# A transformer tower on one core: a bias row added by DMA, a norm written in place, and products of a zero tile in TensorE's pauses

## The chip, the core and the metric

One core of a Trainium2 chip. Its engines are TensorE (PE, with its weight loads as PEld), VectorE (DVE), ScalarE (ACT), GpSimd (POOL) and SyncE (SP), which issues most of the DMAs. The metric is the device time of one execution in microseconds.

## What is computed

16 sequences of 256 tokens, 128 features, float32. Three blocks follow one another:

```python
# block 1 (token block)
h = emb[x];  x1 = h + pos_enc
attn = softmax((x1@Wq+bq) @ (x1@Wk+bk).T / sqrt(512));  x2 = (attn @ (x1@Wv+bv)) @ Wo + bo
x3 = global_layernorm(x1 + x2)              # mean and variance over everything
x4 = relu(x3@W1+b1) @ W2 + b2
h  = global_layernorm(x3 + x4)
# block 2 (attention two), on n = layernorm(h) of each row
probs = softmax(masked(q @ k.T), axis=1) / sqrt(128)
h = h + n + probs @ v
# block 3 (last stage), on m = layernorm(h) of each row
g = mean over tokens of gate(m)             # 8 gates for each sequence
W1m = W1 + sum_e g_e tv_W1[e];  W2m, b1m, b2m likewise   # merged weights for each sequence
res = m + relu(m @ W1m.T + b1m) @ W2m.T + b2m
out = h + layernorm(res) * lng + lnb
```

## The kernel before

Every engine has a program of its own, fully unrolled, and semaphores tie them. The work goes by sequence b (16 of them, NB) in software pipelines: `pipeline(engine, [(stage, lag), ...], NB)` issues, in slot i, each listed stage for sequence i - lag, in the order of the list. A stage waits with `wait_ge` on counters; an engine does its program strictly in order, so a wait holds all that stands behind it on that engine.

In order of time: the tables are loaded and prepared; attention one for each sequence; the first global norm, for which DVE gathers statistics (`global_std(0, ...)`) and PE averages them over partitions in two tiny products (`partition_mean(0, 0)` and `(0, 1)`, L522), while POOL takes the root; the feed-forward part of block 1 in eight chunks of 512 tokens (`hidden_b`, `project_b`, L533 to L552; on DVE `relu_b`, L988 and L991); the second global norm, the same way (`partition_mean(1, 0)` and `(1, 1)`).

Attention two is one pipeline on all engines. For sequence b: ACT's norm_h makes hT, PE's turn_h (lag 1, L582) turns it, DVE takes the row statistics, POOL the root (rstd_h, L1256 and L1259), DVE's shift_h (L1042) makes the shift in two instructions of one column each, ACT normalizes, DVE's add_hn (L1048) keeps h + n and so frees turn_h(b + 2); PE's turn_n, project (L605, L607), logits (L614 to L620) and read (L627 to L629) follow, with DVE's column_max (L1058), ACT's exponentials and DVE's scale_v (L1076, writes vp_s). Then the second row norm: residual_c, statistics, POOL's rstd_h2 (L1263, L1266), DVE's norm_m (lag 8, L1097), which writes the two-buffer tile x13_s and so waits until PE's turn_m (L597) and POOL's keep_m have read it. POOL's keep_m (L1277) copies it into the kept x13 (all 16 sequences); POOL's add_bias_row (lag 9, L1272) adds the row lnb to the kept res2. PE's gate (lag 10, L635) sums up the gates.

In the tail of that pipeline (slots 16 and later) PE also merges weights for the first 8 sequences, chunks 0 to 7 (`merge_w1`, L649; IN_TAIL says in which slot), DVE moves them out of PSUM (`merged`, L1125), and POOL makes the low parts of six of the eight weight tiles of tv_W2 (`split_more`, split_tv2(2) to (7), L1242). After the tail: the second gates (`gates_pe(1, ...)`), chunk 8 of the merge (BEFORE_BIASES = 1), the merged biases, chunks 9 to 15, then `merge_w2` for chunks 16 to 31, behind one wait for all eight splits. DVE writes the merged b2 row, SP stores it to DRAM, and POOL adds it to all of x13 with four accumulating DMAs (L1286). The last stage is a pipeline over the sequences: ACT rounds, POOL's split_d (L1293, L1295) makes low parts, PE's hidden (L707 to L709) and project_out (L721), DVE's residual_d, center (L1169) and finish (L1178, adds res2), SP stores. DVE's residual_d waits for the DMAs into x13, and for add_bias_row.

The zero-tile products of the change go into PSUM banks that nothing reads before they are written anew.

## Time and profile before

| what | us |
|---|---|
| median of 3 runs (lowest, highest) | 298.28 (296.80, 298.54) |
| the profiled execution | 299.39 |
| its span, first to last instruction | 297.6 |
| busy in the span: PE, PEld | 267.0 (90%), 239.3 (80%) |
| busy in the span: DVE, ACT, POOL | 238.6 (80%), 162.8 (55%), 158.5 (53%) |
| mean granted TensorE clock, as a share of full | 0.956 |

A share is a mean over stages whose limits differ; the rows below are read stage by stage. Times in the rows are microseconds from the span's start. In a timeline, like instructions that follow each other stand in one row with their count (x2), and brackets give the idle time of the engine before it and what ended it. Durations of matmuls overlap, since they are pipelined: the pace is the difference of their starts. PEclk is the granted clock, 1.00 for 2.4 GHz and 0.50 for 1.2 GHz.

### The profile page before, as it was taken

The numbers are of one execution on the slowest core, as the hardware profiler recorded it, in microseconds if no ns is written. First come the engines' busy times: TensorE is split into PE (matmuls) and PEld (weight loads), VectorE is DVE, ScalarE is ACT, GpSimd is POOL, SyncE is SP. The second block draws the span as 40 slices with busy tenths as digits, with TensorE's granted clock in tenths as the row PEclk, the third lists the DMA queues.
The fourth block names the chain that finished last, engine by engine and source line by source line (L and its number), as shares of the span: only waits on it lengthen the run. The fifth ranks groups of instructions, "written<-read, shape, count | busy, mean of one in ns | idle before, by whom it ended". The sixth has DMA issues, their size and how long they took to land. (4 is left out here: it accounts for less than half of the span.)

```text
span 297.6 us, 5983 instructions
## 1 busy us (share of the span) xinstructions
PE 267.0 (90%) x1784; PEld 239.3 (80%) x1784; DVE 238.6 (80%) x735; ACT 162.8 (55%) x451; POOL 158.5 (53%) x228
## 2 busy tenths in 40 slices
PE   5999999979999996279999999787899999999990
PEld 4899999967777784167889888677799999999990
DVE  2898888967568767356999999996769839999985
ACT  2155555762646537357789996652300487776640
POOL 2432236114766746232456676766522586888862
PEclk9999999997999999559999999997999999999998
DMA  7994000000000000000000000000019401111111
GB/s 201 391 424 193 2 1 0 3 0 2 0 0 1 2 2 0 0 0 2 1 2 2 0 4 0 3 1 0 2 10 178 99 2 35 38 36 39 36 55 54
DMA packets 7200, 13.56 MB, mean 46 GB/s; under 512 B 600, under 2 KB 5368, under 8 KB 6784
## 3 DMA queue, kind: packets, MB, share of 16 engines
q1 hardware_dynamic: 6592, 11.08, 10.6%
q0 software_dynamic: 576, 2.10, 4.0%
q8 instruction: 15, 0.25, 0.4%
q14 instruction: 17, 0.14, 0.1%
HBM read 11.06 MB, written 2.11 MB: 44 GB/s over the span
## 5 line engine op out<-in xcount | busy, mean ns | idle before, releaser
L852 ACT ACTIVATE z_all<-bank,b1m 128x256 f32<-128x256 f32 x64 | 25.1, 476 | 17.5 <-PE bank L709 17.5
L1194 POOL TENSOR_SCALAR onehot<-z_all,res 128x256 fp32r<-128x256 int32 x16 | 14.8, 927 | 32.8 <-PE bank L472 27.8
L721 PE MATMUL bank<-w2m,z_all 128*128 128x128 f32 x256 | 31.0, 275 | 0.0
L721 PEld LDWEIGHTS bank<-w2m,z_all 128*128 128x128 f32 x256 | 29.9, 192 | 0.0
L1233 POOL TENSOR_TENSOR hid_lo<-hid_act,hid_hi 128x512 fp32r<-128x512 f32 x16 | 20.7, 1298 | 16.2 <-ACT hid_hi L776 14.8
L1178 DVE SCALAR_TENSOR_TENSOR prob<-qk_s,rs,res 128x128 f32<-128x128 f32 x32 | 25.3, 829 | 1.1 <-DVE qk_s L1169 0.7
L1295 POOL TENSOR_TENSOR x_lo<-w1m,x_hi 128x512 fp32r<-128x512 f32 x16 | 21.0, 1310 | 0.0
L750 ACT ACTIVATE probT<-bank 128x512 f32<-128x512 f32 x16 | 9.6, 597 | 19.4 <-PE bank L490 19.4
L988 DVE TENSOR_SCALAR hid_hi<-bank,nbvec 128x512 fp32r<-128x512 f32 x16 | 12.0, 748 | 10.1 <-PE bank L552 9.7
L707 PE MATMUL bank<-w_hi,x_hi 128*128 128x256 f32 x64 | 19.4, 304 | 0.3 <-POOL x_lo L1295 0.2
L776 ACT ACTIVATE hid_hi<-hid_act 128x512 fp32r<-128x512 f32 x16 | 10.1, 632 | 16.0 <-PE bank L552 15.9
L742 ACT ACTIVATE prob<-bank,nmax 128x256 f32<-128x256 f32 x32 | 14.8, 472 | 7.3 <-DVE nmax L912 7.2
L605 PE MATMUL bank<-nT,attn_in 128*128 128x256 f32 x64 | 18.1, 408 | 0.0
L708 PE MATMUL bank<-w_hi,x_lo 128*128 128x256 f32 x64 | 18.0, 281 | 0.0
L709 PE MATMUL bank<-w_lo,x_hi 128*128 128x256 f32 x64 | 18.0, 281 | 0.0
L1256 POOL TENSOR_SCALAR ve<-mv 128x2 f32<-128x2 f32 x16 | 3.6, 223 | 26.8 <-DVE mv L1027 18.9
L499 PE MATMUL bank<-w1m,probT 128*128 128x128 f32 x128 | 17.0, 276 | 0.7 <-DVE x_s L926 0.7
L649 PE MATMUL bank<-gdiag,tv 128*128 128x128 f32 x128 | 16.6, 286 | 1.1 <-DVE gdiag L1109 1.1
L649 PEld LDWEIGHTS bank<-gdiag,tv 128*128 128x128 f32 x128 | 16.0, 201 | 1.7 <-DVE gdiag L1109 1.2
L1293 POOL TENSOR_TENSOR w_lo<-mT,w_hi 128x256 fp32r<-128x256 f32 x16 | 11.7, 731 | 10.2 <-ACT w_hi L845 10.2
L845 ACT ACTIVATE w_hi<-mT 128x256 fp32r<-128x256 f32 x16 | 6.9, 431 | 18.2 <-DVE w2m L1125 16.4
L481 PE MATMUL bank<-qk_s 128*128 128x256 f32 x64 | 16.6, 381 | 0.0
(227 smaller groups left out, 934.2 us busy)
## 6 DMA issues: line engine op xcount, KB each, us to landing
tv<-in_tv_W SPq DMA_DIRECT2D x2, 2048.0 KB, 16.9
x<-b_rows POOLq DMA_DIRECT2D x4, 512.0 KB, 9.3
out<-prob SPq DMA_DIRECT2D x16, 128.0 KB, 1.8
z_all<-in_x SPq DMA_DIRECT2D x1, 1024.0 KB, 8.9
later_in<-in_later SPq DMA_DIRECT2D x1, 647.0 KB
z_all<-in_x SPq DMA_DIRECT2D x2, 256.0 KB, 4.8
z_all<-in_x SPq DMA_DIRECT2D x1, 512.0 KB, 6.9
res<-in_ffn SPq DMA_DIRECT2D x1, 512.0 KB, 9.8
```

Source lines behind the costliest of these rows:

```text
L481: mm = pe.matmul(s_b[u][:, q * T:(q + 1) * T], qk_s[:, u, 0, q * P:(q + 1) * P], qk_s[:, u, 1, :], start=True, stop=True)
L499: mm = pe.matmul(av_b[:, q * P:(q + 1) * P], probT[:, u, k, q * P:(q + 1) * P], xv_all[:, b, k * T + P:k * T + 2 * P], start=(k == 0), sto ...
L605: pe.matmul(qk_b[:, k * T:(k + 1) * T], aw[:, k, :], nT[:, u, :], start=True, stop=True)
L649: mm = pe.matmul(bank[merge_bank(c)][:, j * P:(j + 1) * P], tv1[:, blk + j, :], gdiag[:, 8 * g:8 * g + 8, :].rearrange("p b x -> p (b x)") ...
L707: pe.matmul(dst, w1b_hi[:, u, w], mTb_hi[:, u, :], start=True, stop=False)
L708: pe.matmul(dst, w1b_lo[:, u, w], mTb_hi[:, u, :], start=False, stop=False)
L709: mm = pe.matmul(dst, w1b_hi[:, u, w], mTb_lo[:, u, :], start=False, stop=True)
L721: mm = pe.matmul(o_b[u][:, k * P:(k + 1) * P], hid2[:, u, f, k * P:(k + 1) * P], w2m[:, b, f, :], start=(f == 0), stop=(f == FCH - 1))
L852: act.activation(hid2[:, u, f, :], bank[2 * u + f // 2][:, f % 2 * T:(f % 2 + 1) * T], ACT.Relu, bias=b1m[:, f, b:b + 1]).then_inc(relu2_a ...
L1178: ins = dve.scalar_tensor_tensor(o_s[:, u, k * P:(k + 1) * P], ln_s[:, u, k * P:(k + 1) * P], rs1[:, u, k:k + 1], res2[:, b, k * P:(k + 1) ...
L1233: pool.tensor_tensor(hid_lo[:, f, :], hid_act[:, k, :], hid_hi[:, f, :].bitcast(F32), ALU.subtract).then_inc(lo_pool, 1)
L1295: pool.tensor_tensor(w1b_lo[:, u, :], w1m[:, b, :], w1b_hi[:, u, :].bitcast(F32), ALU.subtract).then_inc(split_ready, 1)
```

## The change

Four things change.

1. A bf16 tile of zeros, `warm` (128 x 256), is set by DVE at the start. `keep_warm(where, n)` issues 2n products of it into a bank, each with 256 columns: 10 at the start, 6 ahead of partition_mean(0, 1), 18, 6 and 22 around the two partition means of the second norm, and 6 in turn_h for 0 < b < 8, behind its two waits and ahead of its transposes. Nothing reads them.
2. The row lnb is not added by POOL (add_bias_row goes). SP stores it to DRAM as 8 rows once it is ready (bparts_dve 2), and POOL adds it to res2 with four accumulating DMAs, issued after those into x13. DVE's finish waits for them (hlb_added); residual_d no longer waits for add_bias_row.
3. norm_m writes x13 itself; keep_m and the two waits for x13_s go, and turn_m reads x13.
4. POOL's splits 2 to 7 leave the tail: 2 and 3 come after POOL's pipeline, 4 to 7 between the two sets of DMAs, and merge_w2 waits for each split when it first needs it. Chunk 8 of the merge goes behind the biases (BEFORE_BIASES = 0). shift_h becomes one instruction.

```diff
--- before.py
+++ after.py
@@ -197,6 +197,7 @@
         b2_dram = nc.dram_tensor("b2_rows", [NB, 2, D], F32, kind="Internal").ap()
+        lnb_dram = nc.dram_tensor("lnb_rows", [8, D], F32, kind="Internal").ap()
         hid2 = z_all[:, NB * D:2 * NB * D].rearrange("p (u f t) -> p u f t", u=2, f=4)
@@ -222,6 +223,7 @@
         nhalf = sb("nhalf", [P, 4])
+        warm = sb("warm", [P, T], BF16)
@@ -309,20 +311,21 @@
 ...
+        warm_set = sem("warm_set")
+        b2_written, lnb_written = sem("b2_written"), sem("lnb_written")
+        hlb_added = [sem(f"hlb_added{q}") for q in range(4)]
@@ -358,7 +361,7 @@
-        BEFORE_BIASES = 1
+        BEFORE_BIASES = 0
@@ -420,6 +423,8 @@
+            sp.wait_ge(bparts_dve, 2)
+            sp.dma_start(lnb_dram, lng[0:8, 1, :]).then_inc(lnb_written, 16)
             sp.wait_ge(biases_ready, 2)
@@ -434,6 +439,12 @@
+            def keep_warm(where, n):
+                for _ in range(2 * n):
+                    pe.matmul(where[:, 0:T], warm[:, 0:P], warm[:], start=True, stop=True)
+            pe.wait_ge(warm_set, 1)
+            keep_warm(bank[7], 5)
             pe.wait_ge(ld_tok, 16)
@@ -552,6 +563,7 @@
+            keep_warm(bank[6], 3)
             partition_mean(0, 1)
@@ -568,8 +580,11 @@
             pipeline(pe, [(hidden_b, 0), (project_b, 1)], NCH)
+            keep_warm(bank[2], 9)
             partition_mean(1, 0)
+            keep_warm(bank[2], 3)
             partition_mean(1, 1)
+            keep_warm(bank[2], 11)
             pe.wait_ge(ld_attn, 16 * 2)
@@ -578,6 +593,8 @@
                 after(pe, hn_ready, b - 1)
+                if isinstance(b, int) and 0 < b < 8:
+                    keep_warm(bank[7], 3)
                 for k in range(2):
@@ -594,7 +611,7 @@
                 for k in range(2):
-                    mm = pe.transpose(t_b[:, T + k * P:T + (k + 1) * P], x13_s[:, u, k * P:(k + 1) * P], ident)
+                    mm = pe.transpose(t_b[:, T + k * P:T + (k + 1) * P], x13[:, b, k * P:(k + 1) * P], ident)
                 mm.then_inc(m_turned, 1)
@@ -656,6 +673,8 @@
                     dc, f = divmod(2 * (c - 16) + j, FCH)
+                    if f == 0:
+                        pe.wait_ge(tv2_split, dc + 1)
                     dst, w = bank[merge_bank(c)][:, j * T:(j + 1) * T], slice(f * P, (f + 1) * P)
@@ -687,7 +706,6 @@
             pe.wait_ge(mT_ready, NB)
-            pe.wait_ge(tv2_split, 8)
             pe.wait_ge(gdiag_split, 2)
@@ -861,6 +879,7 @@
+            dve.memset(warm[:], 0.0).then_inc(warm_set, 1)
             dve.wait_ge(ld_tok2, 16)
@@ -1038,10 +1057,8 @@
                 after(dve, n_ready, b - 1)
-                for k in range(2):
-                    ins = dve.tensor_scalar(nm1[:, u, k:k + 1], mv1[:, u, k, 0:1], rs1[:, u, k:k + 1], -1.0,
-                                            mult, mult)
-                ins.then_inc(shift1_ready, 1)
+                dve.scalar_tensor_tensor(nm1[:, u, :], mv1[:, u, :, 0], -1.0, rs1[:, u, :],
+                                         mult, mult).then_inc(shift1_ready, 1)
@@ -1091,10 +1108,8 @@
                 after(dve, rstd2_ready, b + 1)
-                after(dve, m_turned, b - 1)
-                after(dve, m_kept, b - 1)
-                for k in range(2):
-                    ins = dve.tensor_scalar(x13_s[:, u, k * P:(k + 1) * P], res2[:, b, k * P:(k + 1) * P],
+                for k in range(2):
+                    ins = dve.tensor_scalar(x13[:, b, k * P:(k + 1) * P], res2[:, b, k * P:(k + 1) * P],
                                             mv2[:, u, k, 0:1], rs2[:, u, k:k + 1], sub, mult)
@@ -1152,7 +1167,6 @@
                 dve.wait_ge(mb_added[b // 4], 16)
-                dve.wait_ge(hlb_ready, b + 1)
                 after(dve, out_ready, b + 1)
@@ -1174,6 +1188,7 @@
                 after(dve, stored[u], 8 * (b - u))
+                dve.wait_ge(hlb_added[b // 4], 16)
                 for k in range(2):
@@ -1244,12 +1259,7 @@
             split_tv2(1)
-            pool.wait_ge(bparts_dve, 2)
             root(1)
-            def split_more(i):
-                if NB <= i < NB + 6:
-                    split_tv2(2 + i - NB)
@@ -1265,27 +1275,26 @@
-            twice = lambda t: t.rearrange("p (k d) -> p k d", k=2)
-            def add_bias_row(b, u):
-                after(pool, m_ready, b + 1)
-                pool.tensor_tensor(twice(res2[:, b, :]), twice(res2[:, b, :]),
-                                   lng[:, 1, :].unsqueeze(1).to_broadcast([P, 2, D]), ALU.add).then_inc(hlb_ready, 1)
-            def keep_m(b, u):
-                after(pool, m_ready, b + 1)
-                pool.tensor_copy(x13[:, b, :], x13_s[:, u, :]).then_inc(m_kept, 1)
-            pipeline(pool, [(rstd_h2, 7), (keep_m, 8), (rstd_h, 0), (add_bias_row, 9)], NB, in_tail=split_more)
-            pool.wait_ge(m_kept, NB)
+            pipeline(pool, [(rstd_h2, 7), (rstd_h, 0)], NB)
+            def add_rows(dst, q, rows, done):
+                pool.dma_start(dst[:, 4 * q:4 * q + 4, :].rearrange("p b t -> p (b t)"),
+                               rows.rearrange("(o d) -> o d", o=1).broadcast_to([P, 4 * T]), accum_op=ALU.add)\
+                    .then_inc(done[q], 16)
+            split_tv2(2)
+            split_tv2(3)
+            pool.wait_ge(m_ready, NB)
             pool.wait_ge(b2_written, 32)
             for q in range(4):
-                rows = b2_dram[4 * q:4 * q + 4].rearrange("b k d -> (b k d)").rearrange("(o d) -> o d", o=1)
-                pool.dma_start(x13[:, 4 * q:4 * q + 4, :].rearrange("p b t -> p (b t)"),
-                               rows.broadcast_to([P, 4 * T]), accum_op=ALU.add).then_inc(mb_added[q], 16)
+                add_rows(x13, q, b2_dram[4 * q:4 * q + 4].rearrange("b k d -> (b k d)"), mb_added)
+            for k in range(4, 8):
+                split_tv2(k)
+            pool.wait_ge(m_ready, NB)
+            pool.wait_ge(lnb_written, 16)
+            for q in range(4):
+                add_rows(res2, q, lnb_dram.rearrange("b d -> (b d)"), hlb_added)
```

## Rows read from the trace of the kernel before

**Rows 1.** Busy us by stretch: PE, PEld, DVE, ACT, POOL; then PE clock.

```profile
70.10:73.50 3.40, 3.40 (x10) 2.62 (x9) 2.94 (x7) 1.32 (x2) 0.76 (x2) 0.50 0.00 0
...
117.95:134.90 16.95, 8.90 (x31) 6.93 (x32) 7.73 (x40) 7.71 (x19) 4.75 (x11) 0.50 0.00 0
...
203.40:206.70 3.30, 3.30 (x17) 3.30 (x16) 1.19 (x5) 0.00 (x0) 2.76 (x5) 0.52 0.00 0
...
150.00:180.00 30.00, 29.87 (x206) 26.69 (x205) 29.75 (x156) 27.00 (x92) 19.93 (x43) 1.00 0.01 2
```

**Rows 2.** Timeline, attention two, steady: start us, us, engine, line, operation.

```profile
148.08 0.60 DVE L1097 TENSOR_SCALAR x_s<-res,mv,rs 128x128 f32<-128x128 f32 x2
...
149.31 0.70 PE L614 MATMUL bank<-qk_s 128*128 128x256 f32 x2
...
162.23 0.46 DVE L1076 TENSOR_SCALAR vp_s<-v_s,rsum 128x128 f32<-128x128 f32 x2
...
165.65 0.32 DVE L1042 TENSOR_SCALAR nm<-mv,rs 128x1 f32<-128x1 f32 x2
...
168.12 0.73 POOL L1272 TENSOR_TENSOR res<-res,lng 128x256 f32<-128x256 f32 x1
...
168.44 0.75 DVE L1097 TENSOR_SCALAR x_s<-res,mv,rs 128x128 f32<-128x128 f32 x2
...
182.07 0.70 PE L614 MATMUL bank<-qk_s 128*128 128x256 f32 x2
```

**Rows 3.** Timeline, attention two, tail.

```profile
187.45 1.94 DVE L1076 TENSOR_SCALAR vp_s<-v_s,rsum 128x128 f32<-128x128 f32 x2
...
188.04 1.27 POOL L1242 TENSOR_TENSOR tv_lo<-tv,w_lo 128x512 fp32r<-128x512 f32 x1
...
197.00 0.70 PE L614 MATMUL bank<-qk_s 128*128 128x256 f32 x2 [0.27 <-ACT qk_s L814]
...
201.34 1.61 DVE L1076 TENSOR_SCALAR vp_s<-v_s,rsum 128x128 f32<-128x128 f32 x2
...
203.01 0.67 PE L627 MATMUL bank<-vp_s,prob 128*128 128x128 f32 x2 [1.63 <-DVE vp_s L1076]
...
209.88 0.92 DVE L1097 TENSOR_SCALAR x_s<-res,mv,rs 128x128 f32<-128x128 f32 x2
```

**Rows 4.** Timeline of PE, begin of the last stage.

```profile
235.95 0.28 PE L707 MATMUL bank<-w_hi,x_hi 128*128 128x256 f32 x1
...
236.06 0.28 PE L708 MATMUL bank<-w_hi,x_lo 128*128 128x256 f32 x1
```

**Rows 5.** Timeline, first global norm.

```profile
67.83 0.38 PE L522 MATMUL bank<-gstat,cst 128*128 128x1 f32 x2 [0.57 <-DVE gstat L955]
...
71.70 0.75 DVE L991 SCALAR_TENSOR_TENSOR hid_lo<-bank,nbvec,hid_hi 128x512 fp32r<-128x512 f32 x1
...
73.66 0.39 PE L533 MATMUL bank<-x_hi,w_hi 128*128 128x512 f32 x1
```

**Rows 6.** Timeline of PE, second global norm and filling of attention two.

```profile
117.82 0.58 PE L522 MATMUL bank<-gstat,cst 128*128 128x1 f32 x2 [2.05 <-DVE gstat L949]
...
126.83 0.66 PE L582 MATMUL bank<-cst,hT 128*128 128x128 f32 x2 [3.54 <-ACT hT L793]
...
130.01 1.91 PE L605 MATMUL bank<-nT,attn_in 128*128 128x256 f32 x4
```

**Rows 7.** Groups by line: count, busy us, mean ns, idle before.

```profile
L1076 DVE TENSOR_SCALAR vp_s<-v_s,rsum 128x128 f32<-128x128 f32 x32 | 13.1, 451 | 0.2
```

**Rows 8.** Timeline of POOL, merging and begin of the last stage.

```profile
221.17 3.78 POOL L1286 DMA_DIRECT2D x<-b_rows  x4 [8.53 <-DMA b_rows<-prob]
...
231.03 0.74 POOL L1293 TENSOR_TENSOR w_lo<-mT,w_hi 128x256 fp32r<-128x256 f32 x1 [6.08 <-ACT w_hi L845]
```

**Rows 9.** DMA issues: count, KB each, us from issue to landing.

```profile
x<-b_rows POOLq DMA_DIRECT2D x4, 512.0 KB, 9.3
```

More of the change, by code:

```diff
@@ L311, in build @@
             sem(n) for n in ("h2_ready", "bn2_ready", "aggr2_ready", "var2_ready", "rstd2_ready"))
-        m_ready, m_kept, m_turned, mT_ready, gate_ready, gate_summed = (
-            sem(n) for n in ("m_ready", "m_kept", "m_turned", "mT_ready", "gate_ready", "gate_summed"))
+        m_ready, m_turned, mT_ready, gate_ready, gate_summed = (
+            sem(n) for n in ("m_ready", "m_turned", "mT_ready", "gate_ready", "gate_summed"))
         tv2_rounded, tv2_split, gdiag_split = (sem(n) for n in ("tv2_rounded", "tv2_split", "gdiag_split"))
@@ L316, in build @@
             sem(n) for n in ("g_pe", "gates_ready", "biases_pe", "biases_ready", "merged_pe", "merged_dve"))
-        hid2_ready, hi_ready, split_ready, relu2_act, out_ready, mb_ready, hlb_ready = (
-            sem(n) for n in ("hid2_ready", "hi_ready", "split_ready", "relu2_act", "out_ready", "mb_ready",
-                             "hlb_ready"))
+        hid2_ready, hi_ready, split_ready, relu2_act, out_ready = (
+            sem(n) for n in ("hid2_ready", "hi_ready", "split_ready", "relu2_act", "out_ready"))
         res_ready, bn3_ready, aggr3_ready, var3_ready, rstd3_ready, scaled_ready, o_ready = (
@@ L323, in build @@
         stored = [sem("stored_even"), sem("stored_odd")]
-        b2_written = sem("b2_written")
+        warm_set = sem("warm_set")
+        b2_written, lnb_written = sem("b2_written"), sem("lnb_written")
         mb_added = [sem(f"mb_added{q}") for q in range(4)]
+        hlb_added = [sem(f"hlb_added{q}") for q in range(4)]
         pe_code, peT, ident, avg, diag, merge_c = (
```

## Prediction, made before the changed kernel was run

> **What bounds the kernel now.** I read the page first (the clock line shows three dips, and DVE and PE are both full over long stretches), then busy times by stretch, then the timeline of each place the edit touches. TensorE runs at half of its clock, 1.2 GHz, in three stretches [rows 1]: 70.1 to 73.5, after the first global norm; 117.95 to 134.9, after the second global norm and in the filling of attention two; 203.4 to 206.7, in the tail of attention two. In the first and third PE is busy without a break, so the half clock is paid in full unless another engine is later; in the second it is busy 8.90 of 16.95 us, so most of that stretch is a chain through DVE, POOL and ACT. From 150 to 180 PE (29.87 of 30) and DVE (29.75) are both full [rows 1]. After 182 the merges have begun, and DVE is the late one: its pairs of vp_s, which take 0.46 undisturbed [rows 2], take up to 1.94 while POOL runs add_bias_row and split_tv2 [rows 3]. The reader should see that DVE does not compute longer there. It stands still until POOL's instruction ends, as two rows show: vp_s from 187.45 to 189.39, POOL's split from 188.04 to 189.31 [rows 3].
>
> **Start.** Ten products of the zero tile, before the first table has landed, and one memset on DVE: both lie in the wait for the tables. Nothing in, nothing out: 0.
>
> **First norm (term 1).** A product of 256 columns follows the one before by 0.11 to 0.12 us at full clock [rows 4], so about 0.24 at half. The trace has no product of bf16 with 256 columns; I take 0.12, the same column count. Six of them ahead of the second partition mean are 0.7 us. PE stands idle there for 0.57 and for most of the 0.6 before [rows 5], so they cost 0.1 at most. If they hold the clock, the first chunk's last products end at about 72.0, and the second chunk, which began at 73.66, may begin when DVE's hid_lo is done, at 71.70 + 0.75 = 72.45 [rows 5]. That is 1.2; less the 0.1 and a little waiting for the next hid_lo: gain 1.0. From below: 0, if the clock falls all the same. From above 1.7, half of the 3.4 us at 1.2 GHz [rows 1].
>
> **Second norm and filling (term 2).** 18, 6 and 22 products fill the pauses around the two partition means: 2.2, 0.7 and 2.6 us at full clock against pauses of 2.05 to 2.7 us. They fit if the clock holds, as it does when they follow dense work. The two means then take 0.38 [rows 5] and not 0.58 [rows 6], which is 0.4; turn_h(0) at full clock gives 0.25, and shift_h as one instruction in place of two, 0.32 together [rows 2], 0.1. So the chain is 0.75 ahead. But turn_h(2) waits for hn(0): PE was idle for 3.54 us ahead of it [rows 6], and the new products stand behind that wait in the code, not ahead of it. What fills the pause is only turn_h(1)'s six, so some 2.9 us stay empty. The clock fell after pauses of 2.05 [rows 6] and 1.63 us [rows 3], so I expect it to fall here too. Then turn_h(2)'s six products cost 1.4 on the chain, and turn_h(3)'s some 0.7 more. For that PE gets dense sooner and the clock rises some 2 to 3 us earlier than at 134.9: project takes 1.91 for its first four products at half [rows 6], and logits(0) and project(1) come at full clock, some 1.4. At turn_h(6) and (7) PE is already nearly full, so that 0.7 of products each, less the slack, cost 0.4. The diff says 0 < b < 8: seven slots, not eight. Sum: 0.75 - 1.4 - 0.7 + 1.4 - 0.4 = -0.35, less than I can resolve in such a chain; I take 0. Bounds: -1.5 (the clock stays low till the same place as now) and +2.0 (it never falls: 0.75, plus half of the some 5 us that project(0), the transposes and logits(0) take at half clock, less the 0.4 and 0.7 of products that a slot can't hide).
>
> **Steady part of attention two (term 3).** keep_m and add_bias_row leave POOL, and norm_m writes the kept tile itself. norm_m's pair takes 0.75 beside add_bias_row's 0.73 and 0.60 before add_bias_row has begun [rows 2]; shift_h saves 0.1 more. DVE so loses 0.25 of a slot of (182.07 - 149.31) / 8 = 4.09 us [rows 2]. PE is busy for nearly all of it and can follow by about 0.13 only. Eight slots: 1.0. Bounds 0 and 2.0.
>
> **Tail, three slots (term 4).** Sixteen pairs of vp_s at 0.46 would be 7.4; they take 13.1 [rows 7], so 5.7 us are port waits, all of them in the last five pairs. The three slots from 182.07 to 197.00 take 14.93 [rows 2, 3], though they hold less work than steady ones. POOL's splits and bias rows are gone from them. A steady slot less turn_h's two transposes (0.2) is 3.9; three are 11.7. Gain 3.2. Bounds: 2.6 (three steady slots, 12.3) and 4.0 (some three quarters of the 5.7 off the path).
>
> **Tail, to the gates (term 5).** PE waits 1.63 for the last pair of vp_s, which takes 1.61 in place of 0.46 [rows 3], so about 1.1 is the port; with that pause short the clock should stay up, which gives half of 3.3 us [rows 1], 1.65. Against it: split_tv2(2) and (3), 1.27 each [rows 3], now follow POOL's last root at once, just when norm_m(15) runs on DVE. It takes 0.92 beside keep_m and add_bias_row [rows 3]. Behind it on DVE are merged(4) and (5), and turn_m(15), the last gates and all of the merging wait for it. PE's merges cover some 0.4 of it; I take a loss of 0.9. The Trainium skill (SBUF — State Buffer, "SBUF: two separate sides") says of the port pair that DVE and GpSimd share that whoever starts first holds it for the whole instruction; by that both halves of norm_m would wait for a split each, 2.5 in place of 0.92, and with no cover the loss would be 1.6 and the whole sum 0.7 smaller. Term 5: 1.1 + 1.65 - 0.9 = 1.9; bounds 0 and 2.7.
>
> **Merging and the last stage (term 6).** The biases now go ahead of merge 8: the same work in another order, and b2 is written about 1.0 earlier. POOL then issues four DMAs (3.78 [rows 8]), makes splits 4 to 7 (5.1), waits for nothing more, and issues four more (3.78): from about 220.2 to 232.8. PE asks for the splits one by one, each some microseconds after it is done. split_d(0), which began at 231.03 [rows 8] and takes 2.0, ends at about 234.9; PE asks for it at 235.95 [rows 4]: 1.1 spare, and some 0.5 for the next. The second four transfers land some 9.3 [rows 9] to 16 us after their issue, queued behind the first; the first finish, which waits for one of them, comes some 11 us after PE's 235.95. SP's early store of the bias row, near 70, lies behind loads long issued. So 0, and a loss of up to 2.5 where the second four issues take twice as long. The last stage is the same code with one wait more.
>
> **Sum.** 1.0 + 0 + 1.0 + 3.2 + 1.9 + 0 = 7.1. The profiled execution took 299.39 (span 297.6 and 1.8 around it), so it would take 292.3. The median of the runs shown, 298.28, is 1.1 below that execution; with the same difference, 298.28 - 7.1 = 291.2.
>
> **Rivals.**
> A: the clock holds all through the filling. For: some products come in each slot. Against: 2.9 us stay empty, longer than the pauses after which it fell. It gives the +2.0: 289.2. The Trainium skill (TensorE: Matmul & The Clock Gate, "Part 4: PE-mode transpose") has it that transposes do not bring the full clock as products do, which speaks against A; no run shown here tells transposes from products.
> B: PE becomes the bound in attention two: term 3 is 0, term 4 is 2.6 and term 5 only 1.2. For: PE 29.87 of 30. That is 1.0 + 2.6 + 1.2 = 4.8: 293.5.
> C: POOL is late for the last stage, by 2: 293.2. For: only 1.1 spare. Against: it waits for nothing in between.
> D: products of zeros do not hold the clock, so the change does not do what it says. Then they run at 0.24 where they fill pauses of a fixed length: the 22 take 5.3 and end 2.9 late, the six before them 0.7 late, turn_h(2) to (5) pay about 1.2, 1.2, 1.4 and 0.7 on a PE that is then the bound: -8.1, with term 1 at 0 and 3 to 5 unchanged at 6.1. That makes 300.3, slower. It decides from where the 22 products outlast the 2.6 us pause, so at any clock below about the full one. For: no product here multiplies zeros. Against: it is work of the same columns.
>
> **Chances.** Forecast 0.50 (its own range 289.9 to 292.6), A 0.18, B 0.13, C 0.09, D 0.07, other 0.03. The range 288.0 to 294.3 takes in forecast, A, B and C and leaves out about 0.13. About 1% is what a measurement here can tell from no change, so faster means below 295.3: 0.88, all but D and a little of B and C together; same 0.08; slower 0.04.
>
> **What would show it.** Term 1: full clock from 70 to 73. Term 2: the clock low somewhere between turn_h(2) and project(0), and the six products ahead of each turn_h twice as long there. Terms 3 and 4: slots near 3.95 us, and no vp_s pair over 0.6. Term 5: full clock around the last read, and norm_m(15) over 1.5 beside the splits. Term 6: split_d(0) done before PE asks. The forecast is wrong if the slots stay at 4.1, or if the zero products take 0.24 each after the second norm.

## The result, and the profile after

The changed kernel takes 294.65 us in the median of 4 executions (293.43 to 295.43), the kernel before 298.31 on the same chip: a ratio of 0.9884 (0.9835 to 0.9934). Timed again beside later experiments it was 0.987 (0.9814 to 0.9925). That is faster, as forecast, by 1.2%, but by 3.7 us and not 7.1: no execution came down to 291.2, and the median lies above the range, which ended at 294.3. Single executions of one kernel differ by up to 5.8 us, and the longer ones have the lower granted clock (the changed kernel again: 293.94 us at a mean of 0.977, 297.63 at 0.962); this is why the ratios are no sharper and why I compare stretches of the traces as well.

The profiled execution took 295.13 us, with a span of 293.3; the one before had 299.39 and 297.6. The span is 4.3 shorter. Cut at starts of TensorE's instructions that both kernels have:

| stretch, up to | before | after | forecast gain | gain |
|---|---|---|---|---|
| last product of the feed-forward stage | 115.38 | 115.51 | 1.0 (term 1) | -0.13 |
| logits(4), from there | 33.93 | 34.42 | 0 (term 2) | -0.49 |
| logits(12) | 32.76 | 31.19 | 1.0 (term 3) | 1.57 |
| logits(15) | 14.93 | 12.00 | 3.2 (term 4) | 2.93 |
| last gates | 17.27 | 15.77 | 1.9 (term 5) | 1.50 |
| first product of the last stage | 21.68 | 23.11 | 0 (term 6) | -1.43 |
| end | 61.65 | 61.30 | 0 (term 6) | 0.35 |

Terms 3 to 5 came as forecast in sum, 6.0 against 6.1. What was missing was lost around the three places where TensorE still fell to half clock: at the first norm, in the filling of attention two and behind the last gates. The page of the kernel after, the span and TensorE's granted clock in 40 slices:

```profile
span 293.3 us, 6155 instructions
...
PEclk9999999997999999968999999999979999999998
```

There are still three dips, as I call the stretches at half clock, 1.2 in place of 2.4 GHz (the half clock at the very end, where PE has no work left, does not count). The stretches, with PE, PEld, DVE, ACT and POOL busy and then the clock, answer to [rows 1]:

```profile
69.10:72.75 3.65, 3.65 (x10) 2.91 (x10) 2.93 (x9) 0.60 (x1) 1.12 (x1) 0.54 0.00 1
127.05:134.00 6.95, 5.83 (x26) 4.60 (x25) 2.76 (x13) 3.13 (x9) 1.85 (x4) 0.51 0.00 0
212.70:215.90 3.20, 3.20 (x17) 3.20 (x16) 1.58 (x3) 0.00 (x0) 1.25 (x2) 0.51 0.02 5
...
150.00:180.00 30.00, 29.87 (x211) 27.82 (x212) 29.72 (x157) 28.09 (x96) 14.06 (x31) 1.00 0.01 2
```

The first dip is as long as before and only lies earlier. The second shrank from 17 to 7 us, to TensorE's busy part: PE works 5.83 of 6.95. The third one of before, in the tail, is gone, and a new one stands behind the last gates. The stretch from 150 to 180 shows PE at 29.87 and DVE at 29.72, as before, though a slot is 0.2 us shorter: a busy share near 1 does not tell which of the two engines sets the pace.

First norm, timeline of PE:

```profile
67.03 0.81 PE L444 MATMUL bank<-warm 128*128 128x256 bf16 x6
...
69.72 0.63 PE L545 MATMUL bank<-x_hi,w_lo 128*128 128x512 f32 x1
...
72.61 0.39 PE L546 MATMUL bank<-x_lo,w_hi 128*128 128x512 f32 x1
```

The six products run at full clock and fill the pause of 0.57 us [rows 5]. PE has no idle time in the records from 66 to 69, and the clock falls all the same, 1.0 earlier than in the trace of before. Its last pauses, of 0.49, 0.74 and 0.66 us, lie between 60 and 66, ahead of the products.

Second norm and filling, timeline of PE:

```profile
126.05 0.81 PE L444 MATMUL bank<-warm 128*128 128x256 bf16 x6 [2.75 <-ACT hT L811]
126.70 0.38 PE L599 MATMUL bank<-cst,hT 128*128 128x128 f32 x2
...
128.47 1.44 PE L444 MATMUL bank<-warm 128*128 128x256 bf16 x6 [1.11 <-ACT hT L811]
129.70 0.64 PE L599 MATMUL bank<-cst,hT 128*128 128x128 f32 x2
...
130.56 1.91 PE L622 MATMUL bank<-nT,attn_in 128*128 128x256 f32 x4
...
133.12 1.22 PE L444 MATMUL bank<-warm 128*128 128x256 bf16 x6
```

The products of slots 2 to 4 stand behind the wait for hT and ahead of the transposes that others wait for, so each set delays the chain: 0.65 once, then 1.23 and 1.06 at half clock. The pause of 2.75 stays empty, and the clock falls after it.

The tail: the group of vp_s (answering to [rows 7]), then the timeline around the last norm (answering to the last of [rows 3]):

```profile
L1093 DVE TENSOR_SCALAR vp_s<-v_s,rsum 128x128 f32<-128x128 f32 x32 | 7.6, 279 | 0.2
```

```profile
203.23 1.28 POOL L1257 TENSOR_TENSOR tv_lo<-tv,w_hi 128x512 fp32r<-128x512 f32 x1
203.69 2.12 DVE L1112 TENSOR_SCALAR x<-res,mv,rs 128x128 f32<-128x128 f32 x2
204.46 1.27 POOL L1257 TENSOR_TENSOR tv_lo<-tv,w_lo 128x512 fp32r<-128x512 f32 x1
...
205.87 0.44 PE L614 MATMUL bank<-cst,x 128*128 128x128 f32 x2 [0.58 <-DVE x L1112]
```

vp_s takes 7.6 us in all in place of 13.1: its waits are gone. norm_m(15) pays instead. Its first half ends with the first split and its second half with the second one, 2.12 for work of 0.6.

Behind the last gates, timeline of PE:

```profile
208.89 0.32 PE L657 MATMUL bank<-ghsum,later_in 128*128 128x8 f32 x2
...
210.41 1.06 PE L702 MATMUL bank<-gT,tasks_in 8*128 8x16 f32 x8 [1.08 <-DVE gdiag L1124]
...
211.72 9.04 PE L666 MATMUL bank<-gdiag,tv 128*128 128x128 f32 x64
220.52 0.36 PE L679 MATMUL bank<-onehot,x_hi 128*128 128x256 f32 x1
```

From the gates to the first product of merge_w2 it takes 11.63 us, against 10.20 before: the new half-clock stretch lies inside the 64 products.

### The profile page after: what moved, and what is told of

Same layout as the page of the kernel before. It is cut to its first block and busy times, and to the rows that moved or that the text cites. A ratio compares the mean times of both kernels' runs of the same rounds, so it can differ in the third digit from the quotient of the medians.

```text
span 293.3 us, 6155 instructions
## 1 busy us (share of the span) xinstructions
PE 273.5 (93%) x1888; PEld 246.3 (84%) x1888; DVE 230.7 (79%) x720; ACT 162.6 (55%) x451; POOL 145.3 (50%) x200
## 3 DMA queue, kind: packets, MB, share of 16 engines
HBM read 13.16 MB, written 2.12 MB: 52 GB/s over the span
## 5 line engine op out<-in xcount | busy, mean ns | idle before, releaser
L1248 POOL TENSOR_TENSOR hid_lo<-hid_act,hid_hi 128x512 fp32r<-128x512 f32 x16 | 20.7, 1296 | 16.4 <-ACT hid_hi L794 15.8
L444 PE MATMUL bank<-warm 128*128 128x256 bf16 x104 | 15.4, 300 | 4.9 <-ACT hT L811 3.9
L725 PE MATMUL bank<-w_hi,x_hi 128*128 128x256 f32 x64 | 19.5, 304 | 0.1
L444 PEld LDWEIGHTS bank<-warm 128*128 128x128 bf16 x104 | 10.6, 109 | 7.8 <-ACT hT L811 4.6
L666 PE MATMUL bank<-gdiag,tv 128*128 128x128 f32 x128 | 17.2, 294 | 0.0
L666 PEld LDWEIGHTS bank<-gdiag,tv 128*128 128x128 f32 x128 | 16.6, 209 | 0.6 <-issue 0.2
```

The costliest lines, as they stand in the source:

```text
L444: pe.matmul(where[:, 0:T], warm[:, 0:P], warm[:], start=True, stop=True)
L666: mm = pe.matmul(bank[merge_bank(c)][:, j * P:(j + 1) * P], tv1[:, blk + j, :], gdiag[:, 8 * g:8 * g + 8, :].rearrange("p b x -> p (b x)") ...
L725: pe.matmul(dst, w1b_hi[:, u, w], mTb_hi[:, u, :], start=True, stop=False)
L1248: pool.tensor_tensor(hid_lo[:, f, :], hid_act[:, k, :], hid_hi[:, f, :].bitcast(F32), ALU.subtract).then_inc(lo_pool, 1)
```

## The experiments

Two theories at the start. P: the gain comes from what was taken from POOL, DVE and their shared port, and the zero products give nothing, or cost. Z: the zero products make it, by the clock. All ratios are to the kernel before on the same chip, with the 95% interval.

**No zero products.** `keep_warm` issues nothing.

> The changed kernel without any product of the zero tile (all of keep_warm left out; the edits of POOL, DVE, SP and the DMAs stay). Theory P: the gain of the changed kernel comes from POOL's two operations per slot and their hold on the port shared with DVE (slots 1.57, last three slots 2.93, tail to the gates 1.50 us), and the products are worth about nothing: 293.5 to 295.5 us, with the slots from the fifth on still 3.85 to 3.95 us apart and the vp_s pairs still 0.46 to 0.48. Theory Z: the products and the clock make the gain (10 us less at half clock are worth up to 5): 297.0 to 299.0 us, slots near 4.09.

292.97 us, 0.9813 (0.977 to 0.9857): P, and half a microsecond below its range. The edits without the products are faster than with them: both ratios of the changed kernel, 0.9884 and 0.987, lie above this interval, though the intervals touch. In the trace the slots from logits(4) to (12) are 3.90 apart, the three last slots take 12.00, the way to the gates 15.76: terms 3 to 5 need no zero product.

**Zero products alone**, put into the kernel before at the same places.

> The kernel before with all the products of the zero tile at the places of the change, and nothing else of the change. Theory P: no gain, 298.0 to 299.5 us: the half-clock stretch of the second norm shrinks from 17 to about 7 us, but the seven sets of products in the slots stand ahead of the transposes and give it back; slots near 4.09 us apart. Theory Z: 294.0 to 296.0 us.

301.75 us, 1.0108 (1.0067 to 1.0149): slower, by 2 us more than P said, though the profiled execution (299.06) is in its range. In the filling the half clock lasts from 127.6 to 134.4 only, yet logits(0) comes 19.52 after the last feed-forward product, against 18.33 before, and the slots stay at 4.09. This execution has no dip in the tail and none behind the gates; it is the shortest of the six (the others took 300.47 to 302.94), so it shows less than the whole loss.

**Products at the norms, none in the slots.**

```diff
-                if isinstance(b, int) and 0 < b < 8:
-                    keep_warm(bank[7], 3)
```

> The changed kernel without the six products ahead of the transposes of slots 1 to 7 (those at both norms stay). Theory P: the sets of slots 2 and 3 stand on the path (the transposes follow them, 0.65 and 1.23 us in the trace), those of the later slots lie in TensorE's own pauses: logits of the first slot 1 to 2 us earlier than 134.61, time 293.0 to 294.5 us. Theory Z: without them the clock falls before 127 and rises after 134: logits of the first slot at 134.6 or later, time 295.0 to 297.0 us.

291.8 us, 0.9748 (0.9703 to 0.9792). This is the forecast time, in a kernel that leaves out the slot products. The timeline of PE of this run:

```profile
123.31 0.84 PE L597 MATMUL bank<-cst,hT 128*128 128x128 f32 x4
127.52 0.66 PE L597 MATMUL bank<-cst,hT 128*128 128x128 f32 x2 [3.36 <-ACT hT L809]
...
129.66 0.66 PE L597 MATMUL bank<-cst,hT 128*128 128x128 f32 x2 [1.06 <-DVE res L1063]
...
134.11 0.70 PE L629 MATMUL bank<-qk_s 128*128 128x256 f32 x2 [0.49 <-ACT qk_s L830]
```

The clock falls here too, from 126.1 to 132.9, for 6.8 us, as long as with the slot products: they did not hold it. From the last feed-forward product (116.97) to logits(4) (149.13) it takes 32.16 us, against 34.42 with them: they cost 2.26. The profiled execution was a long one (the clock was down twice as long at the first norm), but another run without slot products, the one with the splits behind the norm below, takes 32.32 there. The timed difference is larger, 0.987 or 0.9884 against 0.9748, some 3.6 to 4.1 us, and some 3 by the medians of all executions (291.8 is 0.977 of 298.66); the intervals allow the 2.3, and I did not settle the rest.

**Splits 2 and 3 behind the last norm.**

```diff
-            split_tv2(2)
-            split_tv2(3)
             pool.wait_ge(m_ready, NB)
+            split_tv2(2)
+            split_tv2(3)
             pool.wait_ge(b2_written, 32)
```

> The changed kernel with POOL's splits 2 and 3 put behind its wait for the last norm (m_ready at 16), so that they no longer run beside norm_m(15). Theory port: norm_m(15) falls from 2.12 to 0.5 to 0.9 us a pair, the gates come 1.2 to 1.5 us earlier than 208.89, and the end follows: 293.0 to 293.8 us; POOL waits 8.92 us for the b2 rows behind them, so the splits cost nothing there. Rival: norm_m(15) is short, but the gates wait for the chain of the last softmax or the merges take it back, time 294.4 to 295.0 us.

293.24 us, 0.983 (0.9784 to 0.9876). norm_m(15), timeline of DVE:

```profile
201.94 0.60 DVE L1112 TENSOR_SCALAR x<-res,mv,rs 128x128 f32<-128x128 f32 x2
```

From logits(15) to the gates it takes 14.96 us, 0.81 less than 15.77. That is the port's price there, less than the 1.2 to 1.5 expected. In the time it is near what can be told. In this execution the clock did not fall at the first norm: 45.4 us from the first hidden product (68.38) to the last of the stage (113.74), against 46.39 after.

**Eight products behind the last gates**, in the pause of 1.08 us.

```diff
             gates_pe(1, bank[5])
+            keep_warm(bank[7], 4)
```

> The changed kernel with eight more products of the zero tile behind the last gates, in the pause of 1.08 us ahead of the biases. Theory pause: the half-clock stretch 212.7 to 215.9 follows from that pause; filled, the clock stays at 2.4 GHz, the way from the last gates to the first merge of W2 falls from 11.63 to about 10.1 us, and the time from 294.65 to about 293.1. Rival narrow: it follows from the products with 8 and 16 columns on both sides of the pause, which the filling leaves in: 11.6 us from gates to merge, 294.2 to 295.2.

293.13 us, 0.9811 (0.976 to 0.9862). Timeline of PE:

```profile
207.56 1.05 PE L444 MATMUL bank<-warm 128*128 128x256 bf16 x8
208.71 1.06 PE L703 MATMUL bank<-gT,tasks_in 8*128 8x16 f32 x8
...
210.02 7.41 PE L666 MATMUL bank<-gdiag,tv 128*128 128x128 f32 x64
217.19 0.36 PE L679 MATMUL bank<-onehot,x_hi 128*128 128x256 f32 x1
```

Gates (207.18) to merge_w2 10.01 us, and the 64 products take 7.41 in place of 9.04: theory pause, and the 1.6 us are the price of that dip. The clock fell there in 9 of the 11 profiled executions with the changed order and no filling, in none of the 3 with it. In the two unfilled ones where it held the way takes 10.01 us too, so the eight products cost nothing. The pause alone does not decide, though. The kernel before has it as well:

```profile
215.80 1.16 PE L649 MATMUL bank<-gdiag,tv 128*128 128x128 f32 x8 [1.08 <-DVE gdiag L1109]
```

There, and in the three runs made from that kernel, the clock held behind the gates.

**One merge ahead of the biases again** (`BEFORE_BIASES = 1`).

> The changed kernel with one merge ahead of the biases again, as in the kernel before. Theory order: the half-clock stretch behind the gates comes from the new order (pause, then 16-column products), and goes with it: gates to first merge of W2 10.2 us in place of 11.63, time 293.0 to 293.6. Rival: it comes from the pause of 1.08 us itself, which stays: 11.6 us, 294.4 to 295.2.

293.85 us, 0.9796 (0.9731 to 0.9861), half clock again from 212.2 to 215.6, and 11.79 us from the gates to merge_w2. The order of the biases is not the cause. The median is level with that of the run above, but the profiled execution (294.85 us) shows nothing that explains it.

**Products ahead of the waits.** None in the slots, but 26 before turn_h(2) and 8 before turn_h(3) waits.

```diff
+                if isinstance(b, int) and b in (2, 3):
+                    keep_warm(bank[7], {2: 13, 3: 4}[b])
                 after(pe, hT_ready, b + 1)
                 after(pe, hn_ready, b - 1)
-                if isinstance(b, int) and 0 < b < 8:
-                    keep_warm(bank[7], 3)
```

> The changed kernel with the slot products taken out of slots 1 to 7 and put ahead of the waits of turn_h(2) (26 products, 3.0 us against 3.36 idle in the kernel without slot products) and turn_h(3) (8, 0.9 against 1.06). Theory place: products ahead of the wait fill the pause and delay nothing, the clock stays up through the filling, and from the last product of the feed-forward stage to the first logits it takes 15.0 to 16.0 us in place of 17.14 without slot products and 19.10 with them: 289.0 to 290.8 us. Rival: the clock falls all the same, because transposes and short products follow, and it is as without slot products, 291.0 to 292.0; or the chain through ACT and POOL is the bound there and TensorE's clock is worth nothing: the clock up, the time 291.0 to 292.0 too.

291.45 us, 0.9735 (0.9676 to 0.9793). Timeline of PE:

```profile
122.61 3.00 PE L444 MATMUL bank<-warm 128*128 128x256 bf16 x26
126.14 0.41 PE L599 MATMUL bank<-cst,hT 128*128 128x128 f32 x2 [0.53 <-ACT hT L811]
...
126.60 1.04 PE L444 MATMUL bank<-warm 128*128 128x256 bf16 x8
...
128.75 1.03 PE L622 MATMUL bank<-nT,attn_in 128*128 128x256 f32 x4
...
131.15 0.70 PE L631 MATMUL bank<-qk_s 128*128 128x256 f32 x2
```

The clock stays at 2.4 GHz through the whole filling. Logits(0) comes 15.57 us after the last feed-forward product, logits(4) after 30.60: 1.56 less than without slot products and 3.82 less than in the changed kernel. Place theory in the trace; against the run without slot products (0.9748) the times are too close to tell apart.

**No slot products, and splits behind the norm.**

> The changed kernel without the slot products and with POOL's splits 2 and 3 behind its wait for the last norm. If both effects are independent their ratios to the changed kernel multiply: 0.9748 x 0.983 / 0.9884 = 0.9695 of the kernel before, 289.6 us. If the earlier gates only make TensorE wait elsewhere (for the split of the first tv_W2 block, or POOL's later rows): 0.9748, 291.1 us.

291.69 us, 0.9761 (0.9711 to 0.9811): no gain over the run without slot products by the time, though the trace shows the tail to the gates at 14.95. Inconclusive.

**An unread addition on POOL in each slot**, of the shape of add_bias_row.

```diff
+            def unread_add(b, u):
+                after(pool, m_ready, b + 1)
+                after(pool, unread, b)
+                pool.tensor_tensor(twice(x13_s[:, u, :]), twice(x13_s[:, u, :]),
+                                   lng[:, 1, :].unsqueeze(1).to_broadcast([P, 2, D]), ALU.add).then_inc(unread, 1)
-            pipeline(pool, [(rstd_h2, 7), (rstd_h, 0)], NB)
+            pipeline(pool, [(rstd_h2, 7), (rstd_h, 0), (unread_add, 9)], NB)
```

> The changed kernel with an addition on POOL in each slot, of the shape and place of the former add_bias_row (0.73 us), into a tile that nobody reads. Theory port: it costs by its hold on the port alone, since nobody waits for it: slots from 3.90 back to 3.98 to 4.09 us, the three last slots 12.4 to 13.5 in place of 12.00, time 295.6 to 297.0 us. Rival: the gain in the slots came from norm_m that writes the kept tile without a second copy, and from shift_h in one instruction; then the unread addition lies in POOL's idle time, slots 3.90, time 294.3 to 295.0.

293.96 us, 0.9853 (0.9792 to 0.9913): the rival. Slots 3.93 us apart, the three last 12.03. norm_m's pair is drawn out again (0.72 at 168.40), but little comes of it.

**Splits 2 to 7 in the tail again**, without bias rows.

> The changed kernel with splits 2 to 7 back in the last slots of attention two, as before, without the bias rows there. Theory port: pairs of vp_s wait again up to 1.7 us, the three last slots take 13.0 to 14.5 us in place of 12.00, norm_m(15) falls to 0.6, time 295.0 to 297.0 us. Rival: the bias rows and the splits had to come together to reach TensorE: slots 12.0 to 12.5, norm_m(15) short, time 293.5 to 294.5.

294.41 us, 0.9853 (0.9787 to 0.9918). The three last slots take 13.00 us: 1.0 of the 2.93. vp_s takes up to 1.42 and norm_m(15) 0.59, so a part comes back and the time is the changed kernel's.

**The changed kernel once more.**

> The changed kernel once more, beside the others on this chip, to have its ratio from more runs: 0.9884 by all theories, 295.2 us; its runs differ by where the clock falls (after the first norm, in the filling, behind the gates), some 1.0 to 1.7 us for each stretch.

294.37 us, 0.987 (0.9814 to 0.9925), as told above. Its profiled execution is the longest of seven (297.63): half clock for some 7 us at the first norm, 10 in the filling and 3.4 behind the gates.

**Both, the unread addition and the splits in the tail.**

> The changed kernel with both the unread addition and splits 2 to 7 in the last slots. Alone, the addition left the three last slots at 12.03 us and the splits made them 13.00, against 12.00 and 14.93 before. Theory sum: 13.0 to 13.2 us; the rest of the former 14.93 is keep_m, the waits on it, and shift_h, time 294.2 to 295.2. Theory queue: together they make POOL late for rstd_h2, on which norm_m and then all of DVE waits: 14.0 to 15.0, time 295.5 to 297.0.

298.38 us, 0.9993 (0.9959 to 1.0027): the whole gain is gone. The three last slots take 14.10 us (181.19 to 195.29), 2.10 more than 12.00, where the two alone cost 0.03 and 1.00. And half clock is back in the tail (202.2 to 205.6), beside the dip behind the gates (215.8 to 219.2), so the way to the gates takes 17.71. The timeline of DVE and POOL:

```profile
181.62 1.80 DVE L1093 TENSOR_SCALAR vp_s<-v_s,rsum 128x128 f32<-128x128 f32 x2
...
181.38 0.73 POOL L1283 TENSOR_TENSOR x_s<-x_s,lng 128x256 f32<-128x256 f32 x1
182.06 1.27 POOL L1257 TENSOR_TENSOR tv_lo<-tv,w_hi 128x512 fp32r<-128x512 f32 x1
```

The three slots take as long as theory queue said, but not for its reason: POOL waits 1.52 us for DVE ahead of its next root (184.85), so it is not late. vp_s ends at 183.42, with POOL's split at 183.33. POOL's addition and split follow each other without a pause, so the first half of vp_s waits for one and the second half for the other. With the addition alone no vp_s pair in the tail takes over 0.85, with the splits alone none over 1.42; here four of the last five take 1.59 to 1.91. That one alone costs less than its length because DVE has some slack there is my reading and not shown.

**shift_h**, in two instructions in the changed kernel; then in one in the kernel before, alone.

```diff
-                for k in range(2):
-                    ins = dve.tensor_scalar(nm1[:, u, k:k + 1], mv1[:, u, k, 0:1], rs1[:, u, k:k + 1], -1.0,
-                                            mult, mult)
-                ins.then_inc(shift1_ready, 1)
+                dve.scalar_tensor_tensor(nm1[:, u, :], mv1[:, u, :, 0], -1.0, rs1[:, u, :],
+                                         mult, mult).then_inc(shift1_ready, 1)
```

> The changed kernel with shift_h in two instructions again (0.32 us a pair in place of 0.15). Theory shift: DVE stands in line in each slot, and the 0.17 us are what the slots gained, because an unread addition on POOL left them at 3.93: slots back to 4.05 to 4.10 us, time 295.3 to 296.5. Theory POOL: the slots gained by norm_m's pair (0.75 to 0.60 us) and POOL's shorter queue: slots 3.90 to 3.97, time 294.2 to 295.0.

> The kernel before with shift_h in one instruction and nothing else of the change. Theory shift: 0.17 us in each of some 14 slots: 295.5 to 296.5 us, slots 3.92 to 3.95. Theory POOL: 297.5 to 298.5, slots 4.05 to 4.10.

In two: 295.64 us, 0.9883 (0.9835 to 0.9931), slots (184.81 - 153.00) / 8 = 3.98. In one, alone: 295.68 us, 0.9916 (0.988 to 0.9953). Timelines of DVE and PE of the latter:

```profile
151.77 0.15 DVE L1041 SCALAR_TENSOR_TENSOR nm<-mv,rs 128x2 f32<-128x2 f32 x1
...
147.93 0.70 PE L614 MATMUL bank<-qk_s 128*128 128x256 f32 x2
...
179.65 0.70 PE L614 MATMUL bank<-qk_s 128*128 128x256 f32 x2
```

Slots of 31.72 / 8 = 3.97 us. Neither theory alone: either edit, shift_h or what was taken from POOL and norm_m, brings a slot from 4.09 to 3.97 or 3.98, both to 3.90 and not to 3.85 (4.09 less twice 0.12). DVE was the late engine; which one sets the pace at 3.90 is not shown, since PE, DVE and ACT are all busy for 28.09 us or more of the 30. This one edit alone gave 2.5 us by the ratio and 2.9 by the medians, most of the 3.7 of the whole change: in its trace the filling up to logits(4) takes 32.21 in place of 33.93, the eight slots 31.72 in place of 32.76, and the three last slots 13.76 in place of 14.93. In two instructions again, the changed kernel lost no time that could be told (0.9883 against 0.9884 and 0.987).

**Zero products in the pauses, in the kernel before.** As in the run with products ahead of the waits, with nothing else of the change.

> The kernel before with the zero products at both norms and ahead of the waits of turn_h(2) and turn_h(3), none in the slots, and nothing else of the change. With those in the slots this was 301.75 us, 1.0108 of the kernel before. Theory place: the way from the last product of the feed-forward stage to the first logits falls from 18.33 to 15.5 to 16.3 us and half of what the rest gave stays: 294.5 to 296.5 us. Rival: the time is bound by DVE from the first slot on, as the slots were at 4.09 before with TensorE at full clock, and the earlier first logits run into DVE's queue: 297.5 to 298.5.

295.95 us, 0.9931 (0.9891 to 0.9971). The same tile, in the slots behind the waits, was 1.0108. Filling 15.96 us to logits(0), against 19.52. Ahead of the waits the products gain, behind them they lose. The run also leaves out the sets of slots 1 and 4 to 7, so how much of the 3.6 is the place alone is not separated; and in this execution the clock held at the first norm (45.4 us for the feed-forward way), which it does not always.

**Three edits together**: products ahead of the waits, eight behind the gates, splits behind the norm.

> Three edits together: no products in the slots but 26 and 8 ahead of the waits of turn_h(2) and turn_h(3), eight behind the last gates, and POOL's splits 2 and 3 behind its wait for the last norm. If they are independent: from the 291.45 us of the filled filling less 0.8 (norm_m(15)) and some 1.2 (no half clock behind the gates): 289.0 to 290.0 us, half clock at the first norm alone. If TensorE's clock behind the gates or in the filling gives nothing by itself: 290.5 to 291.5.

287.46 us, 0.966 (0.9599 to 0.9721), better than both kernels and than expected. The page of this run:

```profile
span 285.2 us, 6155 instructions
...
PEclk9999999999999999999999999999999999999996
```

No dip is left ahead of PE's last product, near 278.5; the 6 in the last slice is an idle PE. Against the changed kernel's span it is 8.1 shorter: up to the last feed-forward product 1.81 (0.94 of it lies ahead of the first hidden product, where the two kernels are the same, and 0.87 is the first norm, where the clock held this time, with the same six products), filling up to logits(4) 3.84, norm_m(15) 0.81, behind the gates 1.62, which makes 8.1.

**Six more products at the first norm**, behind the second mean, in that kernel.

> The kernel with all three edits (287.46 us) and six more products of the zero tile right behind the second mean of the first norm. Theory hold: with the six of the change the clock held after the first norm in 4 of 15 profiled executions, with twelve it holds in nearly all, and the six cost up to 0.7 us ahead of the bias products: 286.6 to 287.8 us, mean clock 0.99 in all runs. Rival: the clock falls as often, and the six cost their 0.7 us: 287.8 to 288.8.

287.99 us, 0.9651 (0.9611 to 0.969). Timeline of PE:

```profile
67.09 0.81 PE L444 MATMUL bank<-warm 128*128 128x256 bf16 x6
...
68.80 0.50 PE L544 MATMUL bank<-x_hi,w_hi 128*128 128x512 f32 x1
69.14 0.40 PE L545 MATMUL bank<-x_hi,w_lo 128*128 128x512 f32 x1
```

Its mean granted clock is 0.992 to 0.996 in all six executions (0.985 to 0.994 with six products), and the times lie within 1.4 us (3.5 with six). The median is not lower: by the mean clock it holds more often, but the time does not show it. One profile only, so how sure it holds is open.

## Why the prediction was wrong, step by step

**Term 1 (1.0) failed by its condition.** "If they hold the clock": it fell all the same, in 11 of the 15 profiled executions with six products there (and in all 3 without them, too few to say that the six help). Where it held, the way from the first hidden product to the last of the stage took 45.4 to 45.5 us, 0.6 to 0.8 less than the 46.16 of the kernel before, so the size was near. I had named the lower bound, 0, and then summed as if the condition were sure.

**Term 2 (0) failed in one part that decided.** The clock fell where I said, after the pause before turn_h(2), and the sets of slots 2 and 3 cost 0.65 and 1.23, 1.9 together where I took 1.4 and 0.7. What failed was the credit of 1.4 for an earlier rise of the clock: it rose at 133.9, 1.0 and not 2 to 3 earlier than before, and the set of slot 4, which I had in the clear, cost 1.06, most of it at half clock. Counted from the last feed-forward product it rose after 19.5 us before, 18.4 in the changed kernel, and 16.0, 16.4 and 17.1 in the three changed kernels with none at turn_h: in these traces the slot products did not bring the rise forward. (With them it came after 15.6 to 19.9 in the other executions, so single traces do not rank them.) Measured by leaving them out, they cost 2.26. The other edits gave 1.33 in the same stretch (33.93 before, 32.60 without zero products) and the norm's own products 0.44 (32.16): 1.33 + 0.44 - 2.26 = -0.49.

**Term 3 (1.0) was too small by 0.6.** DVE's saving was near: 0.17 for shift_h, where I took 0.1, and 0.15 for norm_m, as I took. That PE "can follow by about 0.13 only" was wrong; it follows by 0.2. I took PE's 29.87 of 30 [rows 1] for a floor.

**Term 4 (3.2) held:** 2.93, and no vp_s pair in the tail over 0.48. The mechanism is the port, and the experiments sharpen it: of the former work of POOL, the additions alone cost 0.03, the splits alone 1.00, both together 2.10. The other 0.8 of the 2.93 is not divided up.

**Term 5 (1.9) came to 1.50; its clock part was too large.** The port wait and the dip at 203.4 went, and norm_m(15) costs 0.81 where I took 0.9. But the dip was worth less than the 1.65 that I booked: the execution with zero products alone, which has none there, takes 16.31 us from logits(15) (197.80) to the gates (214.11), only 0.96 less than 17.27, with PE waiting 1.94 for the last vp_s. The other edits gave 1.35 (16.31 less 14.96) where I took 1.1. The trace follows the rule of the Trainium skill (SBUF — State Buffer, "SBUF: two separate sides") that I weighed there: each half waited for one split. By the rule the pair should take 2.5; it took 2.12, since the first split was already under way.

**Term 6 (0) failed.** POOL was in time, as forecast (split_d(0) ends at 229.07, PE asks at 232.00). But with "the same work in another order" I put TensorE's clock behind the last gates at nothing, and it fell there: 1.43 lost. Filling the pause of 1.08 ahead of it keeps the clock up; why this pause brings it down in the changed kernel, and did not in the kernel before, stays open. It is not the order of the biases. Nor is it shown that the dip moved here from the tail: the run with the addition and the splits has both dips, the one with zero products alone neither. (The 0.35 that the last stage gained I did not follow up.)

Of the rivals, D is out: 18 products took 2.14 us, 0.12 each, at full clock. A did not happen. Its price was near: with the clock held and no products behind the waits the filling up to logits(4) takes 30.6, 3.3 less than before, and the 2.0 of A had 1.1 taken off for such products. The rule that I set against A (the Trainium skill, TensorE: Matmul & The Clock Gate, "Part 4: PE-mode transpose") is not decided here: with products between them the transposes ran at full clock from 122 on, and no run has transposes alone. B and C are out, by slots of 3.90 and by the 2.9 us that POOL had to spare. In the traces the miss is 2.8 (7.1 less 4.3): 1.13 in term 1, 0.49 in term 2, 0.27 in term 4, 0.40 in term 5 and 1.08 in term 6, less the 0.57 that term 3 gave more. Term 2 was in reach of reading: I saw that the products stand behind the wait, where they fill nothing, and then gave back in credit what that costs.

## What to carry to other kernels

A filler belongs ahead of the wait whose pause it is to fill, in a length taken from the trace; behind the wait it is work on the critical path, and at half clock it is twice as much. When a term books a clock that no longer falls, book it with its chance, and look at the pauses behind it too. Take a bundle apart: one DVE instruction less in each slot gave, alone, most of what the whole change gave. Before a load is moved off an engine that shares a port, look which two instructions stand back to back: the pair can cost far more than the sum.

## What the runs showed of the hardware that I had not expected

- The clock can fall behind short pauses, and while PE is busy: at the first norm of the changed kernel PE is busy 3.00 of the 3 us from 66 to 69, and the clock goes to half at 69.1. The pauses ahead, of 0.49, 0.74 and 0.66 us, are the same in the executions where it held.
- The same code at the same place kept the clock in some executions and not in others, worth some 1.0 us at the first norm and 1.6 behind the gates. The kernel with twelve products at the first norm has times of 287.43 to 288.84, the kernel before beside it of 297.0 to 300.7: in these executions the time was steadier too.
- Two instructions of POOL that cost 0.03 and 1.00 us by themselves in the three last slots cost 2.10 there back to back.
